# Row maxima of the first attention taken in two pieces, and GpSimd's weight splits moved to a later tile

**Trace summary.** One profiled execution on the slowest core, in us unless ns is written; L12 is line 12 of the kernel. 1 busy time (PEld: TensorE's weight loads), 2 busy tenths in 40 slices (PEclk: granted clock), 3 DMA queues, 4 the chain that ended last, 5 costly groups with the idle time before them and its releaser, 6 DMA issues.

```text
span 524.9 us, 12235 instructions
## 1 busy us (share of the span) xinstructions
PE 455.8 (87%) x4284; PEld 365.9 (70%) x4284; DVE 349.6 (67%) x1117; ACT 356.9 (68%) x1001; POOL 263.9 (50%) x247
## 2 busy tenths in 40 slices
PE   6877889997997599999987998995799999987973
PEld 3555778886776588888864776774688888855652
DVE  2567544457899777777755464998677777645563
ACT  1433443342897888788886874996888887868664
POOL 6552340001235476666642465881866666550990
PEclk9889999998999999999999797999999999997996
DMA  8433400000232422222265000334122322210002
GB/s 248 142 87 60 83 0 1 1 2 0 81 127 97 148 84 83 81 84 82 82 155 88 0 2 20 121 121 125 39 87 87 83 82 83 84 41 0 0 2 81
DMA packets 42185, 37.71 MB, mean 72 GB/s; under 512 B 21986, under 2 KB 28428, under 8 KB 42124
## 3 DMA queue, kind: packets, MB, share of 16 engines
q1 hardware_dynamic: 42124, 36.92, 24.2%
HBM read 27.47 MB, written 9.44 MB: 70 GB/s over the span
## 4 chain that ended last, share of the span: by engine, by line
PE 38%; DVE 28%; ACT 13%; issue 6%; POOL 4%; DMA 1%; DVEq 0%; POOLq 0%; ACTq 0%
DVE big L1205 7%; PE ps L681 6%; PE ps L713 5%; PE ps L551 4%; PE ps L692 3%; DVE ss L1160 3%; DVE nmax L1045 3%; DVE ot L1217 2%; DVE ss L1154 2%; PE ps L571 2%; PE ps L769 2%; PE ps L564 2%; DVE big L1182 2%; DVE qk_all L1148 2%; PE ps L771 2%
## 5 line engine op out<-in xcount | busy, mean ns | idle before, releaser
L904 ACT ACTIVATE big<-big,smax 128x128 f32<-128x128 f32 x256 | 99.3, 390 | 19.8 <-DVE smax L1205 19.8
L430 POOL TENSOR_TENSOR big<-qk_all,scaled 128x1024 f32<-128x1024 f32 x32 | 77.0, 2406 | 52.7 <-DVE big L1182 34.8
L453 POOL TENSOR_TENSOR big<-big,sinv 128x1024 f32<-128x1024 f32 x32 | 60.7, 1897 | 37.5 <-DVE sinv L1211 37.5
L1205 DVE CUSTOM_DVE_ANT_0 big<-ps,mask,qinv 128x128 f32<-128x128 f32 x240 | 67.6, 347 | 4.0 <-PE ps L681 0.9
L658 PE MATMUL ps<-ident,big 128*128 128x128 f32 x256 | 62.1, 284 | 8.7 <-DVE big L1182 2.5
L904 ACT ACTIVATION_READ_ACCUMULATOR big<-big,smax 128x1 f32 x256 | 48.2, 188 | 0.0
L658 PEld LDWEIGHTS ps<-ident,big 128*128 128x128 f32 x256 | 36.0, 140 | 17.2 <-issue 10.7
L846 ACT ACTIVATE big<-ps,bias 128x129 f32<-128x129 f32 (+15 forms) x16 | 18.7, 1170 | 35.0 <-DVE bias L1048 35.0
L571 PE MATMUL ps<-qk_all,big 128*128 128x128 f32 x272 | 38.0, 285 | 5.1 <-DVE big L231 2.7
L417 POOL CAST hs_hi<-x 128x128 fp32r<-128x128 f32 x16 | 4.6, 290 | 75.1 <-DVE x L1088 55.0
L692 PE MATMUL ps<-ident,big 128*128 128x128 f32 x256 | 38.9, 274 | 3.4 <-POOL big L453 1.8
(11 more groups left out here) (165 smaller groups left out, 1255.1 us busy)
## 6 DMA issues: line engine op xcount, KB each, us to landing
v_dram<-v_tmp SPq DMA_DIRECT2D x32, 256.0 KB, 2.0
vs<-v_dram SPq DMA_DIRECT2D x32, 256.0 KB, 2.8
vm<-v_dram SPq DMA_DIRECT2D x62, 128.0 KB, 3.1
scaled<-in_xpos SPq DMA_DIRECT2D x8, 512.0 KB, 6.6
qk_all<-in_rope SPq DMA_DIRECT2D x4, 512.0 KB, 8.9
wqkv<-in_w_qkv SPq DMA_DIRECT2D x2, 768.0 KB, 4.4
big<-in_x SPq DMA_DIRECT2D x4, 256.0 KB, 8.3
out<-qk_all SPq DMA_DIRECT2D x4, 256.0 KB, 2.3
```

Source lines behind the costliest of these rows:

```text
L430: g.tensor_tensor(tc[u].rearrange("p (s h) d -> p s h d", s=2), qk_all[:, t].rearrange("p (s h) d -> p s h d", s=2), scaled[:, 0, :, t:t + ...
L453: g.tensor_tensor(pr.rearrange("p (b k) -> p b k", b=8), sc[u].rearrange("p (b k) -> p b k", b=8), sinv[:, :, None].to_broadcast([P, 8, P] ...
L904: act_fn(sc[u][:, P * c:P * (c + 1)], sc[u][:, P * c:P * (c + 1)], ACT.Exp, scale=-1.0, bias=smax[:, u, c:c + 1], accum_out=ssum[:, c:c + ...
L1205: v.tensor_tensor_reduce(sc[u][:, P * c:P * (c + 1)], s, (mask2_first if t == 0 else mask2)[:].rearrange("p a k -> p (a k)"), scale=qinv[: ...
```

**Timings so far.**

| | before |
|---|---|
| median of 3 runs | 525.23 us (524.93 to 525.99) |
| the profiled execution's own time | 526.67 us |
| its span in the trace | 524.9 us |
| mean granted clock of TensorE, share of full speed | 0.956 |
| busy: TensorE, VectorE, ScalarE, GpSimd | 455.8, 349.6, 356.9, 263.9 us |
| all 16 maxima of line 1045 | 20.6 us, and 23.8 us of idle VectorE ahead of them |

**Task.**

```python
Q, K, V = (jnp.einsum('btd,ed->bte', x, W) for W in (Wq, Wk, Wv))
Qr, Kr = _rotate(Q, cos, sin), _rotate(K, cos, sin)
scores = jnp.einsum('bqd,bkd->bqk', Qr, Kr) / jnp.sqrt(jnp.float32(d))
mask = jnp.tril(jnp.ones((T, T), dtype=bool), k=1)
scores = jnp.where(mask[None, :, :], scores, -jnp.inf)
attn = jax.nn.softmax(scores, axis=-1)
out = jnp.einsum('bqk,bkd->bqd', attn, V)
...
x = _layernorm(x + out)
x = _layernorm(x + ffn(x, ...))   # two layers of local attention and feed-forward
```

**Patch.** The maximum of a tile that has unmasked banks (tiles 4 to 15) becomes two reductions: one over the unmasked banks, released by the last matmul of the last unmasked bank, and one over the masked rest, released by the mask as before. The bias takes the lower of the two negated maxima. GpSimd makes the four groups of low parts first, then waits for the tenth tile's result (`s_o1` at 10), and then does both weight splits and the scaling of the tables.

```diff
@@ -90,6 +90,7 @@
         std = sb("std", [P, TILES])
         rstd = sb("rstd", [P, TILES])
         nmax = sb("nmax", [P, 2])
+        nmax_full = sb("nmax_full", [P, 2])
         bias = sb("bias", [P, 2])
         rsum = sb("rsum", [P, 2])
         rinv = sb("rinv", [P, 2])
@@ -144,6 +145,7 @@
         s_vp, s_v = sem("v1_in_psum"), sem("v1_saved")
         s_vx = [sem(f"v1_rows_moved_{j}") for j in range(GROUPS)]
         s_s1, s_m1, s_b1, s_e1 = sem("scores1"), sem("max1"), sem("bias1"), sem("exp1")
+        s_sf1, s_mf1 = sem("scores1_unmasked"), sem("max1_unmasked")
         s_t1, s_pv1, s_ri1, s_o1 = sem("p1_transposed"), sem("out1"), sem("rinv1"), sem("res1")
         s_xk = sem("next_key_added")
         s_te1 = {"scalar": sem("pt1_saved_by_scalar"), "vector": sem("pt1_saved_by_vector")}
@@ -375,12 +377,11 @@
                     part = slice(GROUP * j, GROUP * (j + 1))
                     pool.wait_ge(s_qkh, 2 * j + s + 1)
                     g.tensor_tensor(lo[:, part], roped[:, s, :], hi[:, part].bitcast(F), ALU.subtract).then_inc(s_qkl, 1)
-            for j in range(2):
+            for j in range(GROUPS):
                 qk_low(j)
+            pool.wait_ge(s_o1, 10)
             split_wqkv(0)
-            qk_low(2)
             split_w12(0)
-            qk_low(3)
 
             def scale_cos(l, c):
                 rows = slice(CHUNK * c, CHUNK * (c + 1))
@@ -548,8 +549,10 @@
                     m += m % 2
                     q, k = (qt_hi[:, P * i:P * (i + 1)], qt_lo[:, P * i:P * (i + 1)]), (kt_hi[:, c:c + m], kt_lo[:, c:c + m])
                     for n_part, (a, b) in enumerate(((0, 0), (0, 1), (1, 0))):
-                        mm(ps[:, c // 512, 0:m], q[a], k[b], start=n_part == 0,
-                           stop=n_part == 2 and c // 512 not in masked, skip_group_check=True)
+                        ins = mm(ps[:, c // 512, 0:m], q[a], k[b], start=n_part == 0,
+                                 stop=n_part == 2 and c // 512 not in masked, skip_group_check=True)
+                    if c // 512 == masked[0] - 1:
+                        ins.then_inc(s_sf1, 1)
                 m = min(n - d, 512 - d % 512)
                 ins = mm(ps[:, d // 512, d % 512:d % 512 + m], ident_bf[:], mask1[:, 0:m], start=False, stop=True, skip_group_check=True)
                 if n - d > m:
@@ -1040,12 +1043,21 @@
                 v.tensor_tensor(roped[:, s, :], rope_tmp[:, 0, :], rope_tmp[:, 1, :], ALU.add).then_inc(s_qkt, 1)
 
             def maximum1(i):
+                scores = ps[:, 0:4, :].rearrange("p b n -> p (b n)")
+                col = slice(i % 2, i % 2 + 1)
+                unmasked = 512 * (i // 4)
+                after(dve, s_e1, i - 1)
+                if unmasked:
+                    dve.wait_ge(s_sf1, i - 3)
+                    v.tensor_reduce(nmax_full[:, col], scores[:, 0:unmasked], AX.X, ALU.max, negate=True).then_inc(s_mf1, 1)
                 dve.wait_ge(s_s1, i + 1)
-                after(dve, s_e1, i - 1)
-                v.tensor_reduce(nmax[:, i % 2:i % 2 + 1], ps[:, 0:4, :].rearrange("p b n -> p (b n)")[:, 0:keys1(i)],
-                                AX.X, ALU.max, negate=True).then_inc(s_m1, 1)
+                v.tensor_reduce(nmax[:, col], scores[:, unmasked:keys1(i)], AX.X, ALU.max, negate=True).then_inc(s_m1, 1)
                 dve.wait_ge(s_m1, i + 1)
-                v.tensor_scalar(bias[:, i % 2:i % 2 + 1], nmax[:, i % 2:i % 2 + 1], SCALE1, None, ALU.mult).then_inc(s_b1, 1)
+                if unmasked:
+                    dve.wait_ge(s_mf1, i - 3)
+                    v.tensor_scalar(bias[:, col], nmax[:, col], nmax_full[:, col], SCALE1, ALU.min, ALU.mult).then_inc(s_b1, 1)
+                else:
+                    v.tensor_scalar(bias[:, col], nmax[:, col], SCALE1, None, ALU.mult).then_inc(s_b1, 1)
 
             def residual1(i):
                 v.reciprocal(rinv[:, i % 2:i % 2 + 1], rsum[:, i % 2:i % 2 + 1]).then_inc(s_ri1, 1)
```

**After the run.** The kernel now needs 0.74% less time.

The changed kernel takes 521.5 us (median of 4 executions, 521.05 to 522.37) where the kernel before takes 525.08 us beside it: a ratio of 0.9926, 95% interval 0.9906 to 0.9946 (the ratios are estimated together with their intervals; the two medians alone give 0.9932). Run twice more on the chip it gave 0.9922 (0.9892 to 0.9951) and 0.9915 (0.9892 to 0.9939). It is faster, by 0.5% to 0.9% in the first comparison.

The account below looks back on a forecast made before the run. The first stage was held bound by scores, row maximum and VectorE's save: 3.2 us gained in tiles 7 to 15, about 0.15 us lost each in tiles 5 and 6, sum -2.9 us, hence 522.4 us (521.2 to 524.2).

Parts of the forecast that it names:

- the chain of the first stage: Tiles 7 to 15: scores, row maximum, VectorE's save, TensorE's products; through the exponential to the next transposes.
- nine gains forecast for tiles 7 to 15: First stage: gains from starting the maximum at the last unmasked bank, scaled by the masked rest; 3.2 us in all.
- at most that 0.53 us or so: Late tiles: bound on the gain from an earlier maximum, TensorE's 0.53 us wait for VectorE's save in tile 13.
- the largest term of its sum, tile 11: Tile 11, masked rest of 513 columns: lead 1.05 us, gain 0.85 us, of which TensorE's slack passes about 0.6.
- A loss of 0.15 us each: Tiles 5 and 6: about 0.15 us lost each, the maximum standing right behind VectorE's other work while scores are long.
- the price of the split: Each split maximum: the second reduction's fixed part of about 0.15 us, with a gap perhaps 0.2 us.
- The prediction's way to a longer time: Narrow-rest tiles: two reductions and waits cost more than the lead; 0.15 us lost in twelve tiles, 527 us; slower 0.05.
- The moved weight splits and table scalings: GpSimd: some 20 us of moved work ending near 97 us, 30 us before its next consumer; nothing expected.
- The prediction's other way to a longer time: Tiles 10 to 13: GpSimd's work beside them slows VectorE; 0.15 us lost in twelve tiles gives 527 us; slower 0.05.

**Why the prediction was right in kind and too small in size.**

**Right: what gains, and by how much in nearly every tile.** The prediction said that the chain of the first stage runs through the row maximum, that VectorE stands idle while the scores are made, and that a reduction begun at the last unmasked bank would end earlier. The main cause of the measured outcome is this overlap: from the exponential of tile 6 to that of tile 15 the kernel took 62.45 us before and 58.93 us after, 3.52 us less, and with the two-piece maxima alone it took 58.97 us. With the two reductions kept but both released by the last scores, the same stretch took 64.12 us, so two reductions gain nothing by themselves. Of the nine gains forecast for tiles 7 to 15 (0.5, 0.2, 0.25, 0.35, 0.6, 0.2, 0.25, 0.35 and 0.5 us), eight came within 0.08 us of the measured ones (0.50, 0.16, 0.23, 0.40, 0.82, 0.17, 0.25, 0.41 and 0.58).

**The step that failed: what the chain can pass on.** The forecast was a gain of 2.8 us (525.23 to 522.4); measured by the medians were 3.6 us in the first comparison, and 5.1 and 3.7 us in the two later ones. The prediction held that a late tile can pass on "at most that 0.53 us or so", the time for which TensorE waits for VectorE's save, and with a like bound cut the largest term of its sum, tile 11: it found a gain of 0.85 us there and put down "about 0.6", because TensorE's slack would pass no more. Measured were 0.82, and 0.58 in tile 15. The matmul rows of tile 11, whose ends overlap the next ones, show 0.31 us of idle time ahead of the last products and 0.25 ahead of the next transposes, 0.56 us together, which is near the "about 0.6". The weight loads of the same places stood idle for 0.50 and 0.44 us before the change and for 0 and 0.15 after it: 0.79 us were there to be had and were passed. From tile 7 to tile 15 the forecast was 3.2 us, and 3.52 came.

**Mis-sized too: tiles 4 to 6.** A loss of 0.15 us each was forecast, since there VectorE's rotations, and not the scores, hold the maximum back. Between exponentials tile 5 took 6.18 us before and 6.31 after, tile 6 6.15 and 6.17: 0.13 and 0.02 us, half of what was forecast. Tile 4, which the sum put at nothing, gained 0.11 us where traces of like clock are compared (from the exponential of tile 3 to its own: 3.73 us with GpSimd's move alone and 3.62 with the split alone, at full clock in both; 5.12 us before and 5.01 in one execution of the changed kernel, each with a half-clock stretch of about the same length). Taken together the stage gained 3.5 us where 2.9 were forecast.

**Right in total, wrong in make-up: the price of the split.** The prediction priced a second reduction at 0.15 us and a gap, 0.2 us in all. With both reductions released by the last scores each of tiles 7 to 15 did pay 0.19 us (64.12 less 62.45 us, over nine tiles). But the two reductions of tile 13 then end 2.08 us after the first began (97.55 to 99.63), against 2.02 us for the one of before: only 0.06 us, because the second starts 0.09 us before the first has ended. Another 0.06 us is the bias operation with its second operand, 0.21 us in place of 0.15. The rest, some 0.07 us, was not taken apart. The Trainium skill, page "Vector Engine (DVE) Microarchitecture Reference", section "Measured stream behaviour on trn2", gives 1.04 ns a column and about 75 ns an instruction once queue overlap is counted. The 1.04 ns a column that the prediction worked out here agrees with it, and the 0.06 us is near its 75 ns. The prediction's way to a longer time, that the two reductions cost more than the lead where the masked rest is narrow, did not come: tiles 8 and 12, with the narrowest rest (129 columns), gained 0.16 and 0.17 us.

**Right: GpSimd's move gives nothing in the first stage.** The moved weight splits and table scalings were forecast to end near 97 us, 30 us before GpSimd's next work, and to cost nothing; they ended at 97.97 us (96.54 + 1.43), 26.45 us before it. With the move alone the kernel's ratio was 1.0012 (0.998 to 1.0045), tiles 7 to 15 took the same 62.45 us, and the maxima beside GpSimd's work kept their 1.89 and 2.02 us. The prediction's other way to a longer time, that GpSimd would slow VectorE there, is thereby answered. The Trainium skill, page "SBUF — State Buffer", section "Who interferes with whom", names the reductions as operations of VectorE that do not contend with GpSimd on this chip, and the two durations agree.

**Left out: what an execution can differ by outside the change.** The forecast of 522.4 us took 525.23 less the sum, with 521.2 as the low end; the median came at 521.5, near that end, and single executions of the changed kernel lie between 519.46 and 522.98 us. Ahead of tile 6 and behind tile 15 the traces differ by about as much as the change is worth. From the span's start to tile 6 the changed kernel took 53.38, 50.32 and 52.66 us in three executions, and 52.39 us was taken before. From tile 15 to the end it took 408.29, 409.65 and 408.45 us, the kernel before 410.06, the one with the maxima alone 411.89 and 413.18, the one with GpSimd's move alone 411.08, the one with both reductions released by the last scores 411.62. The largest single piece there is a stretch at the start of the first local attention in which TensorE ran near 1.2 GHz: from VectorE's last save of keys to its first save of an output it took 20.9 us in both traces of the kernel with the maxima alone, in place of 17.5 to 18.1 in the three of the changed kernel.

**What stays open.** 3.5 us alone would be a ratio of 0.9933, which lies inside all three intervals of the changed kernel; the three ratios themselves, 0.9915 to 0.9926, ask for 0.4 to 1.0 us more (0.0074 to 0.0085 of 525.2 us is 3.9 to 4.5 us). In the first pair of traces 1.77 us of gain lie behind tile 15, most of them in a shorter half-clock stretch between the two layers; the prediction had put everything outside the first stage at nothing.

The granted clocks of the executions explain part of the rest. An execution's mean granted clock was below 0.955 in 24 of 36 executions of the kernel before, in 7 of 10 with GpSimd's move alone, in 9 of 16 with the two-piece maxima alone, and in 1 of 14 of the changed kernel. Among the executions at 0.955 or more (a line drawn after the fact) the means are 525.3 us before (12 executions), 521.5 us with the maxima alone (7) and 521.4 us with the whole change (13). At like clock the gain is thus 3.9 us, near the stage's 3.5, and the two kernels with the split differ by 0.1 us, far less than their executions scatter (519.5 to 522.6 us); over all executions the means differ by 4.5 us, so some 0.6 us of that goes with the changed kernel's fewer executions at a lower clock. Why it had fewer is not shown. In the traces the kernel with the maxima alone had the stretch at the first local attention both times and the changed kernel in none of three, though one of these had a shorter one just ahead of it (granted clock 0.63 and 0.52 from 163 to 167 us), and with the move alone there was one close by as well (0.87, 0.50 and 0.78 from 169 to 175 us). Run side by side the maxima alone and the whole change came to ratios of 0.9918 and 0.9915.

**What to carry to other kernels.**

A reduction over several PSUM banks can start at the bank that is finished, not at the last one: its gain is the time that the remaining banks take to fill, less about 0.2 us here for the second reduction and the joining of the two, and it counts only where the reduction ends the wait of the next engine. Before cutting a gain to an engine's slack, read the slack off the rows that overlap least: in tile 11, the one tile read in this way, the weight loads showed what could be won (0.79 us of 0.94), and the matmul rows too little (0.56 us). Where executions differ by more than a change is worth, compare the interval between two events that bracket the change: here it repeated within 0.1 us where the whole time of one kernel moved by 3.5 us. That works where the granted clock is the same throughout the interval in every trace, as it was here.

**What the runs showed of the hardware.**

Two reductions in a row cost less than the fixed part of a single one suggests: the 1793 columns of tile 13 took 2.08 us in two pieces and 2.02 us in one, though a line through single reductions has a fixed part of 0.15 us.

TensorE's half-clock stretches are not a property of the idle time ahead of them alone. At the start of the first local attention TensorE stood idle for 1.40 and then 1.57 us in the kernel with the maxima alone, and for 1.40 and 1.58 us in the changed kernel; the granted clock of the following 10 us was 0.56 in the one, and 1.00 in the other. The projections behind tile 2 show the same: four products took 1.96 us before the change and 3.63 us in the first trace after it, behind 1.92 and 1.91 us of idle time. Ahead of that, both had run four projections near half clock, 3.10 and 3.54 us (granted clock 0.62 and 0.55), and then scores at 2.4 GHz (1.00). Behind the idle time the clock was 1.00 in the one kernel and 0.52 in the other.
